# Attention probabilities turned by VectorE and a trip through DRAM in place of TensorE, with their halves taken one slot later

### What does this kernel compute?

```python
scores = jnp.einsum('bqhgd,bshd->bhgqs', qg, k) * sm_scale
allowed = (j <= i) & (j > i - SLIDING_WINDOW)   # window of 128
scores = jnp.where(allowed[None, None, None], scores, neg)
attn = jax.nn.softmax(scores, axis=-1)
out = jnp.einsum('bhgqs,bshd->bqhgd', attn, v).reshape(B, S, N_Q_HEADS * HEAD_DIM)
return out @ wo
```

### What was edited?

VectorE turns the normalised probabilities in blocks of 32 x 32. The 128 x 128 turn is completed by a write to DRAM and a read back (`move_keys`), which leaves the keys in another order (key = 4 j + b in place of 32 b + j), so that keys and masks are stored in a spread order that undoes it. ScalarE and VectorE take the high and low half, and GpSimd the mask, in the slot that uses them, not at the end of the slot before. In the products of the values the low half of the probabilities is waited for before the third product, and the output projection waits for the low half of its input before its third product. The first cut is 12 projections, before it was 9. The last batch step of the kernel (idle) and the first block keep TensorE's transposes. The difference of values sits in PSUM; the weight loads are issued after the first slot's move; some small tiles share the room of v_nat.

```diff
-CUTS = [0, 9, 18, 28, 39, 51, 60, 65, 72]
+CUTS = [0, 12, 18, 28, 39, 51, 60, 65, 72]
...
+        bounce = nc.dram_tensor("bounce", (QB, 32, QB, P), F32, kind="Internal").ap()
+        probs = sb("probs", [P, GQ * P])
...
+        v_diff = p_t[:, 0, 0:(QB - 1) * HD]
...
+            return spread(kT[half][:, :]) if PROJ[i] == "K" else q2[parity][half][:, PIECE[PROJ[i]], :]
+
+        def spread(tile):
+            return tile.rearrange("p (t b j) -> p t j b", b=QB, j=32)
...
+                def move_keys(k):
+
+                    sp.wait_ge(probs_ready, k + 1)
+
+                    sp.dma_start(bounce.rearrange("a j b n -> (a j) (b n)"), probs[:, :]).then_inc(keys_out, 16)
+                    sp.wait_ge(keys_out, k * 16)
+                    sp.dma_start(p_keys[:, :].rearrange("p (a n) -> p a n", a=QB), bounce.rearrange("a j b n -> (j b) a n")).then_inc(keys_moved, 16)
+
                 def group(G, half, kind):
+                    for b in range(PAIR):
+                        for r in range(QB):
+                            if not (kind == "last" and b == 1):
+                                move_keys(slot(G, b, r) + 1)
+                            if r == 0:
+                                loads(G, half, kind, b)
...
-                            pe.wait_ge(pt_lo, k + 1)
+                            pe.wait_ge(pt_hi, k + 1)
                             if r == 0:
                                 pe.wait_ge(v_hi, step(G, b) + 1)
-                            for i, (a, w) in enumerate([(0, 0), (0, 1), (1, 0)]):
+                            for i, (a, w) in enumerate([(0, 0), (1, 0), (0, 1)]):
                                 if r == 0 and a == 1:
                                     pe.wait_ge(v_lo_done, step(G, b) + 1)
+                                if w == 1:
+                                    pe.wait_ge(pt_lo, k + 1)
...
-                            if r < QB - 1:
+                            if idle and r < QB - 1:
+                                pe.wait_ge(vd_lo, NG * PAIR)
                                 turn_probs(k + 1)
...
-                            pe.wait_ge(o_done, k + 1)
+                            pe.wait_ge(o_hi, k + 1)
...
+                                    if h == 0 and a == 1:
+                                        pe.wait_ge(o_done, k + 1)
...
-                            if r == QB - 1 and not idle:
-
-                                turn_probs(k + 1)
...
+                    if turns is None:
+                        act.wait_ge(*moved)
+                        nc.scalar.copy(heads(pT[0][:, 0, :]), by_heads(p_keys[:, :])).then_inc(pt_hi, 1)
...
+                            if not (kind == "first0" and (b, r) == (0, 0)):
+                                probs_hi(k, r + 1 if idle and r > 0 else None, (keys_moved, k * 16))
                             if r < QB - 1:
                                 exps(k + 1)
...
-                            if not (idle and r == QB - 1):
-                                probs_hi(k + 1)
...
+                    nc.vector.tensor_tensor(p_s[:, :, 0:P], p_s[:, :, 0:P], scale, ALU.mult).then_inc(probs_scaled, 1)
+                    dve.wait_ge(probs_scaled, k)
+                    dve.wait_ge(pt_hi, k)
+                    nc.vector.transpose(probs.rearrange("p (b h j) -> p b h j", b=QB, h=GQ),
+                                        p_s[:, :, 0:P].rearrange("p h (b j) -> p b h j", b=QB)).then_inc(probs_ready, 1)
...
+                            late_fold = r == QB - 1 or (idle and r > 0)
+                            if r < QB - 1 and not late_fold:
+                                fold_max(k + 1, r + 1)
...
+                            if not (kind == "first0" and (b, r) == (0, 0)):
+                                probs_lo(k, not (idle and r > 0))
...
+                            if late_fold and not (idle and r == QB - 1):
+                                fold_max(k + 1, (r + 1) % QB)
...
-                            if not (idle and r == QB - 1):
-                                probs_lo(k + 1)
-                                if idle:
-                                    place_probs(k + 1)
...
+                            if r > 0 and not idle:
+                                place_probs(slot(G, b, r))
...
-                                if part == 0 and r < QB - 1 and not idle:
-                                    place_probs(slot(G, b, r + 1))
```

More of the change, by code:

```diff
@@ L116, in table, with spread_keys @@
             return tab[:, 2 * S + i * P:2 * S + (i + 1) * P]
+        def spread_keys(mask):
+            return mask.rearrange("p (j b) -> p b j", b=QB)
         causal = table(0).unsqueeze(1).to_broadcast([P, GQ, P])
@@ L134, in program @@
         vd = pair("vd", [P, QB - 1, HD])
-        v_nat, v_diff = sb("v_nat", [P, QB - 1, HD]), sb("v_diff", [P, QB - 1, HD])
+        v_nat = sb("v_nat", [P, (QB - 1) * HD])
+        p_keys = sb("p_keys", [P, GQ * P])
         wq_s = pair("wq_s", [P, KT, GQ * HD])
@@ L188, in program @@
         yo = [rot[0], rot[1], over("yo2", "v_hi", [P, D]), over("yo3", "v_lo", [P, D])]
[L189 to L194, removed]
+        small = [v_nat[:, i * QB * NE:(i + 1) * QB * NE].rearrange("p (t e) -> p t e", e=NE) for i in range(8)]
+        logits, top, eq, mix, lane = small[:5]
+        at = small[5].bitcast(U32)
+        at_f, share = small[6][:, :, 0:2], small[7][:, :, 0:2]
+        lead = v_nat[:, 8 * QB * NE:8 * QB * NE + QB]
         rings = ps("rings", [P, 2, 512])
@@ L218, in program @@
         dve_chain = sem("dve_chain")
+        masks_spread = sem("masks_spread")
+        probs_scaled, keys_out, keys_moved = sem("probs_scaled"), sem("keys_out"), sem("keys_moved")
         x_normed, acc_ready = sem("x_normed"), sem("acc_ready")
@@ L280, in q_or_k, with rotated, by_heads, heads @@
         def q_or_k(half, parity, i):
-            return kT[half][:, :] if PROJ[i] == "K" else q2[parity][half][:, PIECE[PROJ[i]], :]
+            return spread(kT[half][:, :]) if PROJ[i] == "K" else q2[parity][half][:, PIECE[PROJ[i]], :]
+        def spread(tile):
+            return tile.rearrange("p (t b j) -> p t j b", b=QB, j=32)
+        def rotated(i, par):
+            return rot[par].rearrange("p (t j b) -> p t j b", b=QB, j=32) if PROJ[i] == "K" else rot[par][:, :]
+        def by_heads(tile):
+            return tile.rearrange("p (a h i) -> p h a i", a=QB, h=GQ)
+        def heads(tile):
+            return tile.rearrange("p (h a i) -> p h a i", a=QB, h=GQ)
         def keys_before(r):
@@ L346, in _, with loads @@
                     reload_x(b)
-                def group(G, half, kind):
+                def move_keys(k):
[3 more added lines that the diff above has]
+                    sp.dma_start(p_keys[:, :].rearrange("p (a n) -> p a n", a=QB), bounce.rearrange("a j b n -> (j b) a n")).then_inc(keys_moved, 16)
+                def group(G, half, kind):
+                    for b in range(PAIR):
[4 more added lines that the diff above has]
+                                loads(G, half, kind, b)
+                def loads(G, half, kind, b):
+                    if b == 1:
+                        if kind == "ln":
+                            sp.wait_ge(spare_turned, spare_at(f"L{PAIR}{KT - 1}"))
+                            reload_x(PAIR)
+                        elif kind == "last":
+                            sp.wait_ge(proj_ready, ring_at(G, 0, "V") + 1)
+                            for row in (0, P // 2):
+                                sp.dma_start(b_base_in[row:row + 1, :], b_base.unsqueeze(0)).then_inc(b2_loaded, 16)
+                        return
                     sp.wait_ge(w_split, G * PIECES + QKV_PIECES)
@@ L355, in group @@
                         sp.dma_start(r_nat, w_router).then_inc(w2_loaded, 16)
-                        sp.wait_ge(proj_ready, ring_at(G, 0, "V") + 1)
-                        for row in (0, P // 2):
-                            sp.dma_start(b_base_in[row:row + 1, :], b_base.unsqueeze(0)).then_inc(b2_loaded, 16)
                         return
+                    if kind == "first1":
+                        sp.wait_ge(spare_turned, spare_at(f"L{B - 1}{KT - 1}"))
+                        reload_x(B - 1)
                     g = 0 if kind == "ln" else G + (1 - HKV * half)
@@ L474, in turn_probs @@
                     for h in range(GQ):
-                        mm = pe.transpose(p_t[:, 0, h * P:(h + 1) * P], probs[:, h, :], ident)
+                        mm = pe.transpose(p_t[:, 0, h * P:(h + 1) * P], probs[:, h * P:(h + 1) * P], ident)
                     mm.then_inc(turned, 1)
@@ L745, in exps, with probs_hi @@
                                              accum_out=rsum[:, h:h + 1]).then_inc(exped, 1)
-                def probs_hi(k):
+                def probs_hi(k, turns=None, moved=None):
                     act.wait_ge(pv_done, k)
-                    act.wait_ge(turned, k + 1)
-                    nc.scalar.copy(pT[0][:, 0, :], p_t[:, 0, :]).then_inc(pt_hi, 1)
```

(55 more changed lines are left out.)

30 lines of the change are left out of this document (12 added, 18 removed).

### What did one profiled run look like?

One profiled execution on the slowest core, in us unless ns is written; L12 is line 12 of the kernel. 1 busy time (PEld: TensorE's weight loads), 2 busy tenths in 40 slices (PEclk: granted clock), 3 DMA queues, 4 the chain that ended last, 5 costly groups with the idle time before them and its releaser, 6 DMA issues.

```text
span 1472.7 us, 22421 instructions
## 1 busy us (share of the span) xinstructions
PE 1431.1 (97%) x7364; PEld 1182.9 (80%) x7364; DVE 1054.6 (72%) x1770; ACT 801.7 (54%) x2120; POOL 740.3 (50%) x646
## 2 busy tenths in 40 slices
PE   6899999999999999999999999999999999998998
PEld 4688888888888888878888888888888888877787
DVE  6787677677677777767777776777776777877764
ACT  3555555555555555566555555555555555555441
POOL 4555645555455645556554554545455554543021
PEclk9999999999999999999999999999999999999999
DMA  9401010101001010100201010100101010100011
GB/s 352 160 1 44 30 43 28 43 28 41 30 0 43 29 44 29 43 30 30 78 24 43 30 44 28 43 28 4 58 10 43 28 43 29 44 1 1 1 58 58
DMA packets 48751, 64.25 MB, mean 44 GB/s; under 512 B 5790, under 2 KB 22302, under 8 KB 48684
## 3 DMA queue, kind: packets, MB, share of 16 engines
q1 hardware_dynamic: 48684, 63.41, 13.2%
HBM read 59.21 MB, written 4.19 MB: 43 GB/s over the span
## 4 chain that ended last, share of the span: by engine, by line
PE 72%; DVE 9%; ACT 7%; POOL 6%; issue 5%; DMA 1%; SPq 0%; DVEq 0%; POOLq 0%; ACTq 0%
PE rings L437 27%; PE p_w L647 18%; PE p_s L444 11%; PE p_o L623 5%; PE p_o L632 3%; POOL kT_lo L1395 3%; PE p_t L475 3%; ACT p_s L744 2%; POOL swap L1391 2%; DVE p_s L1055 1%; DVE nmax L1057 1%; ACT swap L731 1%; ACT swap L730 1%; PE rings L588 1%; PE rings L569 1%
## 5 line engine op out<-in xcount | busy, mean ns | idle before, releaser
L437 PE MATMUL rings<-hT,wq_s_hi 128*128 128x512 f32 x1024 | 324.7, 394 | 2.3 <-DVE rot L1041 1.4
L1391 POOL TENSOR_TENSOR swap<-swap,tab 128x512 f32<-128x512 f32 x129 | 167.6, 1299 | 254.0 <-ACT swap L731 254.0
L744 ACT ACTIVATE p_s<-p_s,nmax 128x128 f32<-128x128 f32 x512 | 174.8, 342 | 166.8 <-DVE nmax L1057 166.8
L1046 DVE TENSOR_TENSOR rot<-rot,swap 128x512 f32<-128x512 f32 x160 | 180.7, 1129 | 62.0 <-POOL swap L1391 56.3
L437 PEld LDWEIGHTS rings<-hT,wq_s_hi 128*128 128x128 f32 x1024 | 188.5, 189 | 38.2 <-DVE rot L1041 1.8
L647 PE MATMUL p_w<-wo_s_hi,oT_hi 128*128 128x512 f32 x512 | 212.2, 415 | 4.2 <-DVE oT_lo L1198 2.4
L647 PE MATMUL p_w<-wo_s_hi,oT_lo 128*128 128x512 f32 x512 | 201.4, 393 | 0.0
L647 PE MATMUL p_w<-wo_s_lo,oT_hi 128*128 128x512 f32 x512 | 200.4, 391 | 0.0
L437 PE MATMUL rings<-hT,wq_s_lo 128*128 128x512 f32 x512 | 200.2, 391 | 0.0
L735 ACT CAST q_hi<-rot 128x512 fp32r<-128x512 f32 x128 | 79.6, 622 | 198.2 <-DVE rot L1046 197.5
L1041 DVE TENSOR_TENSOR rot<-rings,tab 128x512 f32<-128x512 f32 x160 | 110.5, 690 | 65.8 <-ACT swap L731 64.0
(11 more groups left out here) (226 smaller groups left out, 3226.8 us busy)
## 6 DMA issues: line engine op xcount, KB each, us to landing
wq_in<-in_L_attn_wq SPq DMA_DIRECT2D x16, 1024.0 KB, 5.5
wo_in<-in_L_attn_wo SPq DMA_DIRECT2D x16, 1024.0 KB, 5.2
acc<-in_L_attn_x SPq DMA_DIRECT2D x7, 1024.0 KB, 9.8
wm<-in_L_wmod SPq DMA_DIRECT2D x6, 1024.0 KB, 13.7
wk_in<-in_L_attn_wk SPq DMA_DIRECT2D x16, 256.0 KB, 5.8
wv_in<-in_L_attn_wv SPq DMA_DIRECT2D x16, 256.0 KB, 6.2
out<-rot SPq DMA_DIRECT2D x8, 256.0 KB, 2.0
out<-yo SPq DMA_DIRECT2D x8, 256.0 KB, 2.0
```

The lines of the kernel that those rows point to most:

```text
L437: mm = pe.matmul(dst[:, :], lhs, hT[b_next][rhs][:, k, :], start=(at == 0), stop=(at == MM - 1))
L744: nc.scalar.activation(p_s[:, h, 0:P], p_s[:, h, 0:P], ACT.Exp, bias=nmax[:, h:h + 1], accum_out=rsum[:, h:h + 1]).then_inc(exped, 1)
L1046: nc.vector.tensor_tensor(rot[par][:, :], rot[par][:, :], swap[par][:, :], ALU.add).then_inc(rope_sum, 1)
L1391: nc.gpsimd.tensor_tensor(swap[par][:, :], swap[par][:, :], sin, ALU.mult).then_inc(sin_done, 1)
```

### What were the times without the change?

| What | Value |
| --- | --- |
| median of three runs | 1472.52 us (1472.32 to 1476.81) |
| profiled execution, its own time | 1474.42 us |
| span of the profile | 1472.7 us |
| granted TensorE clock | 0.997 |
| TensorE (PE) busy | 1431.1 us, 97% |
| VectorE (DVE) busy | 1054.6 us, 72% |
| ScalarE (ACT) busy | 801.7 us, 54% |
| GpSimd (POOL) busy | 740.3 us, 50% |
| chain that ended last | PE 72%, DVE 9%, ACT 7%, POOL 6%, issue 5% |

### What happened to the run time?

Slower: a run takes 6.2% more time than it did.

The changed kernel takes 1565.42 us (median of 4 runs, 1561.78 to 1569.51) against 1474.66 us for the kernel before on the same chip: a ratio of 1.0616, with a 95% interval of 1.058 to 1.0652. It is 91 us slower; the forecast was 1492 us, about 19 us slower.

The account below looks back on a forecast made before the run. The prediction took TensorE, busy 97% of the span, as the bound. Its sum: 1472.5 - 56 (transposes removed) + 70 (two waits per batch step) + 5 (projection banks) = 1492 us, 8 times in 10 between 1440 and 1532 us.

Parts of the forecast that it names:

- 124 sets are worth 56 us, all on the path: TensorE's queue: removing a slot's four transposes saves 0.45 us a set, 56 us for 124 sets.
- The two waits of the first slot are 2.2 us in each of 32 steps, 70 us: Between batches: products wait for the late high half, an output product for its low half; together 2.2 us a step, 70 us.
- 4.3 had been put: First slot: from the start of the exponentials to the low half's end, 3.5 us before, 4.3 us with VectorE's transpose.
- 4.4 had been put: First slot: last output product begins at 387.69 us; after scores (1.4 us) and twelve projections (2.7 us), products start at 392.1.
- 0.75 had been put: VectorE: the added transpose takes an estimated 0.75 us, from the 0.69 us of neighbouring PSUM operations.
- outside the first slot a slot of about 10 us hides the new work: Between most blocks, a slot of about 10 us hides VectorE's transpose and the 4.2 us DRAM round trip.
- Projection banks freed later, 5 us: Projection banks: the longer VectorE queue frees them later, adding some 5 us.

Follow-up runs that it names:

- the run with late halves only: Changed kernel without VectorE's transpose, without the DRAM trip and with keys in natural order, so no turn of the probabilities: 1503.06 us, ratio 1.0193.

### Why was the prediction wrong?

The direction was right (slower), the size was not: about 19 us were forecast, 91 us measured. The likeliest case was 1492 us with a range from 1440 to 1532.

**The main cause.** TensorE waits for low halves that come late out of the in-order queues of the other engines. The change puts the halves and masks of the probabilities behind other work in those queues, adds VectorE's transpose and slower key copies to them, and puts a trip through DRAM ahead of the high half. The largest loss is in the last slot of a batch step. From start to start of TensorE's products (mean of 30 steps), the stretch up to its value products grew from 5.83 to 6.65 us and these products from 1.43 to 2.46 us: 1.85 us a step, some 59 us in 32 steps, where the prediction had nothing. Three comparisons divide the 91 us. With the kernel before stripped of its transposes, the time fell by 15 us (1.0% of it). The later halves, masks and waits, without any transpose in either kernel, brought it from 0.9898 to 1.0193 times the kernel before, 43 us. The new path (VectorE's transpose, the trip through DRAM, the spread keys, and a stall that the trip put ahead of the feed-forward weights) brought it from 1.0193 to 1.0616, 62 us, the larger part. And -15 + 43 + 62 = 90. Of the new path, the trip gave 34 us when left out alone, 13.9 of them by the stall; the transpose gave 26 and the spread keys 10.

**"124 sets are worth 56 us, all on the path."** This step did not hold: the 0.45 us a set is what TensorE's starts show, but the time did not fall by it. Left out of the kernel before, the sets gave 15 us; left out where the halves are late, 4.7 us (1507.78 to 1503.06 us; 6.5 by the ratios), while the waits of TensorE's weight loads for the low half of the probabilities grew from 24.2 to 52.9 us. In the first of these two comparisons the first three slots of a step got 1.0 us shorter and the last 0.49 us longer. In both, VectorE took the low half from SBUF and was slower at it, which may hide a part of the gain; that was not separated. A 97% busy engine was taken for the only bound. In the kernel before its weight loads already waited 12.3 us for the low half of the last query tile and 7.6 us for that of the keys, so small gaps of two other chains were there to be seen. From its list of waits:

```profile
PEld p_s L444 <- DVE q_lo L1192: 12.3, 31, 1.2
PEld p_s L444 <- POOL kT_lo L1395: 7.6, 28, 0.3
```

**"The two waits of the first slot are 2.2 us in each of 32 steps, 70 us."** The mechanism was right: the trip landed late, the exponentials stood behind the high half, and the low half of the output ended 4.2 us after they began, where 4.3 had been put. The size was too large: the long wait was 0.77 us in the step shown and 21.6 us in all, and at the products TensorE waited 8.2 us for the high half. TensorE reached them later than put: from its last output product to the products pass 5.4 us in the step shown, where 4.4 had been put, because the four transposes of the values that open a step (0.4 us) and a wait ahead of them had been left out. What stood behind the long wait was not the trip: without the write and the read the wait for the low half of the output was still 21.8 us, and without VectorE's transpose (0.72 us; 0.75 had been put) it fell to 1.5 us.

**The step that failed: outside the first slot a slot of about 10 us hides the new work.** This put the last slot of a step at nothing, and it cost some 59 us. The trip itself was hidden there: in the step shown its keys had landed about 2.2 us before ScalarE took them (by the read's median of 2.7 us). But the high half stood behind the last query tile and a weight piece in ScalarE's queue, the low half behind an addition in VectorE's, and TensorE waited. No term stood for it. The second slot had none either, and its value products grew from 1.36 to 1.76 us. With TensorE's transposes put back and only the later places kept, the kernel took 1507.78 us, 35 us more than before by the ratio of 1.0237, and the last slot's value products took 2.22 us. Undoing the place in this one slot gave 11 us; the mask, still late, became the next wait.

**The spread keys** were not costed. ScalarE's copy of the key tile went from 0.62 to 1.17 us, and TensorE's wait for the keys from 0.6 to 26.8 us; with the natural order the kernel took 1555.1 us, 10 us less, and the wait was still 16.3 us.

**"Projection banks freed later, 5 us."** Not seen: the wait for VectorE on the banks was 2.6 us after and 3.2 us before.

**The end of the program.** The weights of the feed-forward part were loaded behind the first slot's move in SyncE's queue, and TensorE stood for 13.9 us. With the trip left out the stall was gone. This could have been read from the diff. With those loads issued first the kernel took 1559.72 us, within the uncertainty of the changed kernel's time, and 4.8 us of the stall were left.

What was not settled: how much of the 43 us for the later places is the masks, how much the halves, and how much the first cut of 12; and how much of TensorE's missing gain without transposes comes from the slower low half alone. Nor was the clock: it was 0.988 over the span against 0.997, which by the spans is some 14 us more of missing clock (an estimate), a part of it in the pause for the feed-forward weights, where TensorE had nothing to do.

### What carries over to other kernels?

Before crediting a saving to the busiest engine, look at how close the second chain is: list the small waits of its weight loads, and take away the work in question in one run. Here 0.45 us a set gave 0.12 us (15 us by 124) in the run that left them out. Work that is moved to a later place in an in-order queue is paid for where a wait of another engine stands ahead of it: go through what precedes it in each queue, not only through when its data arrive. And when a queue gets a new wait, look at what stood behind it, above all the loads that happen only once.

### What did the runs show of the hardware?

- A subtraction by VectorE of 128 x 512 elements took 681 ns on average when one input lay in PSUM (TensorE's transposes kept, halves late), 857 ns in the changed kernel where both lie in SBUF, and 1016 ns in the kernel before without transposes. In the run with late halves only, one that ran beside a GpSimd subtraction (at 449.68 us) took 1.67 us, where the median was 0.68. The Trainium skill, SBUF — State Buffer, in "Who interferes with whom", says that a VectorE instruction with two SBUF inputs contends with a GpSimd instruction that reads SBUF, and one with at most one such input, outside the modes that use two ports, does not; the traces agree with both halves. The lines, of the changed kernel and then of the one with TensorE's transposes put back (busy us, mean ns):

```profile
L1125 DVE TENSOR_TENSOR pT_lo<-p_keys,pT_hi 128x512 fp32r<-128x512 f32 x124 | 106.2, 857 | 29.2 <-ACT pT_hi L793 29.2
```

```profile
L1119 DVE TENSOR_TENSOR pT_lo<-p_t,pT_hi 128x512 fp32r<-128x512 f32 x128 | 87.2, 681 | 5.9 <-ACT pT_hi L792 5.5 <-ACT pT_hi L795 0.3
```

- A ScalarE copy of 128 x 512 float32 elements that writes with a stride of 32 elements took 1168 ns against 622 ns. GpSimd's subtraction into the same strided tile took 1525 ns at least, against 1282 ns at least with the natural order; the medians (1533 and 1732 ns) go the other way, and what else ran beside it differs, so they do not tell what the stride costs.
- VectorE's transpose of 128 x 512 float32 elements in blocks of 32 x 32, from PSUM to SBUF, took 716 ns, about as long as an addition of that size.
- A write of 256 KB to DRAM landed in 2.0 us and a read of it in 2.7 us; the write took up to 6.4 us, the longest where weight loads were under way.
- The granted clock of TensorE fell from 1.0 to 0.50 within a pause of 13 us without work, and was at 0.50 in the first 3 us of work behind it.
